# Tile 0 of the feed-forward layer started inside attention 1, and down matmuls that wait by quarter

## The chip, the cores and the metric

The kernel runs on all 8 cores of one Trainium2 chip, each with 2 of 16 sequences; the cores exchange nothing. The time is that of the slowest core in microseconds (us). One core has TensorE (PE, matmuls, with weight loads as PEld), VectorE (DVE), ScalarE (ACT), GpSimd (POOL) and SyncE (SP), which here issues every DMA. Engines run their own instruction streams and meet through semaphores.

## The reference, in short

For x of shape (16, 2048, 1024), one pre-norm transformer layer:

```python
h = layernorm(x)
q = concat(h @ Wq, rope(h @ Wqr)); latent = h @ Wkvd
k = concat(latent @ Wku, rope(h @ Wkr)); v = latent @ Wvu      # 16 heads
p = exp(s - max(s)) / (sum(exp(s - max(s))) + exp(lobo_log))   # s causal, scaled
x = x + (p @ v) @ Wo
h = layernorm(x)
x = x + bitlinear(silu(bitlinear(h, w_gate)) * bitlinear(h, w_up), w_down)
```

`bitlinear` rounds its input per row to 127 steps of the row's largest absolute value, and its weights to -1, 0, 1 times their mean absolute value. The inner width is 4096.

## The kernel before

A core runs five blocks: prologue 0, attention 0, prologue 1, attention 1 (one pair for each of its two sequences) and one feed-forward block for both. At the end of a block every engine has finished and SP has waited for the last stores; the next block's instructions start behind that.

**Attention** (`stage_attention(s)`) is written as a stream of 674 steps, x = 0 to 673. Eight pairs of heads have 80 steps each: in step x TensorE computes one block of row scores (line 823) whose maximum VectorE takes (927), for x up to 639. 26 steps later the transposed scores of the same item are computed (843), ScalarE makes exponentials of them (1019), and 31 steps later the products with V follow (882). When a query block of a head is done (at steps 590, 594, 598, 606, 614, 626, 638, 654 and 670 for the last ones), VectorE divides by the sum (947 to 957) into one of two buffers oS, and SP stores it to the scratch `a_scr` in DRAM (793) two steps later. VectorE's next write to the same oS waits until that store has landed. Queries and keys of the next pair are projected 18 steps behind (209, 216), into PSUM bank 6, up to step 577; the last pair has none, and bank 6 is idle there. Bank 7 has the products, banks 0 to 5 the scores.

Beside this, attention 1 rounds the feed-forward weights piece by piece: SP loads a piece (735), GpSimd scales and rounds it (1139), ScalarE converts it (1058), SP stores it (803). From step 590 SP loads the finished weights back: `wosb` (2 MB, the output projection's, waits for the last query eviction of GpSimd, line 239) at 590, quarters of gate and up (1 MB each) at 602, 614, 626 and at 638 to 654. SP's stream is in order, so a wait in it holds what comes behind.

**Feed-forward** goes over 32 tiles of 128 rows. SP loads a tile's attention rows by a transposing DMA (`aT`, 1191) and its x (1195). TensorE projects them (16 matmuls of 512 columns, psO, 1248), VectorE adds x (1322), takes statistics (1326, 1330), ScalarE takes the root (1300), VectorE normalizes and rounds (1336 to 1367), SP transposes the result (`xqT`, 1202). Then TensorE does gate and up in four quarters (psG, psU, 1271), 128 matmuls a tile; ScalarE applies silu, VectorE multiplies (1377), finds the maximum (1380) and rounds in four quarters (1405, 1409), SP transposes each quarter (`gqT`, 1231), each after the landing of the one before and the first after the down matmuls of the tile before. TensorE does the 64 down matmuls of tile t-1 (psD, 1289) behind the gate and up matmuls of tile t; the last tile's stand alone at the end. The projection of tile t+1 stands behind the first quarter of tile t. For tile 0 all of it up to `xqT` stands ahead of the first gate matmul, in a row.

Of the kernel before, what the change touches and what calls it, by code (L numbers as in the profile page):

```python
# [20 lines left out]
T = 2048  # L21
# [33 lines left out]
def build_program():  # L55
# [82 lines left out]
    with nc.Block() as blk:  # L138
# [14 lines left out]
        def _(vector):  # L153
# [3 lines left out]

    att = ExitStack()
# [14 lines left out]
    QT = [[sb("QT%d%d" % (b, h), [128, T], BF16, att) for h in range(2)]  # L173
          for b in range(2)]
    KT = [[sb("KT%d%d" % (b, h), [128, T], BF16, att) for h in range(2)]
          for b in range(2)]
    qtmp = [sb("qtmp%d" % b, [128, 512], F32, att) for b in range(2)]
    qswp = sb("qswp", [128, 512], F32, att)
    S = pst("S", [128, 4096], F32, att)
# [479 lines left out]
    f_w_in, f_wo_in = sems("f_w_in", 12), sem("f_wo_in")  # L659

    ffn_load = {590 + 12 * i: i for i in range(4)}
# [21 lines left out]
    def stage_attention(s):  # L683
# [43 lines left out]
        with nc.Block() as blk:  # L727
            @blk.sync
            def _(sync):
# [85 lines left out]
            def _(tensor):  # L815
# [72 lines left out]

                def transposed_maxima(p, Q, hd):
# [11 lines left out]
                for x in range(NSTEP):  # L901
# [15 lines left out]
            def _(vector):  # L917
# [71 lines left out]

                if s == 0:  # L990
                    vector.wait_ge(lobo_exp, 1)
                for x in range(NSTEP):
# [13 lines left out]
                    if x in unit_done:  # L1006
                        normalize(*unit_done[x])

            @blk.scalar
            def _(scalar):  # L1010
# [12 lines left out]
                for x in range(NSTEP):  # L1023
# [8 lines left out]
                    if x in maxima_at:  # L1032
# [6 lines left out]
                                  512 * (4 + r % 3)]).then_inc(slot_free, 1)  # L1039
                    if s == 0 and x in next_root:  # L1040
# [105 lines left out]
    for s in range(SEQ):  # L1146
# [8 lines left out]
    f_x_in, f_aT = sems("f_x_in", 2), sems("f_aT", 2)  # L1155
    f_o_ps, f_x2, f_h2 = sem("f_o_ps"), sem("f_x2"), sem("f_h2")
    f_xq, f_xqT = sem("f_xq"), sems("f_xqT", 2)
    f_g_ps, f_u_ps, f_d_ps = sem("f_g_ps"), sem("f_u_ps"), sem("f_d_ps")
    f_gate, f_gup, f_q, f_gT = (sem("f_gate"), sem("f_gup"), sem("f_gupq"),
                                sem("f_gT"))  # L1160
    f_o, f_out = sem("f_o"), sems("f_out", 2)
    f_var, f_std = sem("f_var"), sem("f_std")
    w8d = sb("w8d", [128, 32 * E], FP8, ffn)
    aT = [sb("aT%d" % b, [128, E], BF16, ffn) for b in range(2)]
    xb = [sb("fx%d" % b, [128, E], F32, ffn) for b in range(2)]
    x2 = [sb("x2_%d" % b, [128, E], F32, ffn) for b in range(3)]
    h2 = sb("h2", [128, E], F32, ffn)
    xq = sb("xq", [128, E], BF16, ffn)
    xqT = [sb("xqT%d" % b, [128, E], BF16, ffn) for b in range(2)]
# [5 lines left out]
    fst = sb("fst", [128, 16], F32, ffn)  # L1175
    fmv = sb("fmv", [128, 16], F32, ffn)
    mx = sb("mx", [128, 16], F32, ffn)
    fg = sb("fg", [128, NTILE], F32, ffn)
    fu = sb("fu", [128, NTILE], F32, ffn)
    fd = sb("fd", [128, NTILE], F32, ffn)  # L1180
    psG = pst("psG", [128, 1024], F32, ffn)
    psU = pst("psU", [128, 1024], F32, ffn)
    psD = pst("psD", [128, 1024], F32, ffn)
    psO = pst("psO", [128, 1024], F32, ffn)
    with nc.Block() as blk:
        @blk.sync
        def _(sync):
# [24 lines left out]
            load_tile(0)  # L1212
# [6 lines left out]
            transpose_xq(0)  # L1219
# [22 lines left out]
        def _(tensor):  # L1242
# [12 lines left out]
            tensor.wait_ge(f_wo_in, 16)  # L1255
            project(0)
            for t in range(NTILE + 1):
# [22 lines left out]
                if t > 0:  # L1280
# [16 lines left out]
        def _(scalar):  # L1297
            def root(t):
                scalar.wait_ge(f_var, t + 1)
                scalar.activation(out=fmv[:, 3:4], in_=fmv[:, 1:2],  # L1300
                                  func=AF.Sqrt, bias=epsc[:, 0:1]).then_inc(
                                      f_std, 1)
# [180 lines left out]
```

## Time and profile before

| | us |
|---|---|
| median of 3 runs | 2755.83 |
| the runs | 2755.2, 2755.83, 2988.3 |
| profiled execution, its own time | 2766.86 |
| its span, slowest core (core 4) | 2765.2 |
| spans of the 8 cores | 2744.0 to 2765.2 |

The span runs from the first to the last instruction of the slowest core. The profiled execution's own time is 1.7 us above that span and 11.0 us above the median. In the trace's rows the time in brackets is how long the engine stood idle before an instruction and what ended the wait. PEclk is the clock granted to TensorE, as a share of its full speed.

### The profile page before, as it was taken

To read this page: it belongs to the slowest core of one execution; us is meant where nothing else is said; L and a number is where in the kernel's file an instruction comes from. 1 tells how busy PE (TensorE), PEld (TensorE's weight loads), DVE (VectorE), ACT (ScalarE), POOL (GpSimd) and SP (SyncE) were. 2 spreads that over 40 slices of the span, in tenths; PEclk is the share of its full clock that TensorE was granted. 3 is DMA by queue.
4 is the path that set the end of the run, shared out by engine and by line. 5 is a ranking of instruction groups with operands and counts; after the bars stand their busy time and mean duration, and the time that the engine had idled before them with its cause. 6 is when DMAs were issued, how large, how long until landed. Compare 5 with 4: busy or idle time off the path is not lost.

```text
span 2765.2 us, 55862 instructions; the slowest of 8 cores (2744.0 to 2765.2 us)
## 1 busy us (share of the span) xinstructions
PE 2562.3 (93%) x16578; PEld 1282.4 (46%) x16578; DVE 1772.3 (64%) x3264; ACT 1235.1 (45%) x2026; POOL 610.6 (22%) x1060
## 2 busy tenths in 40 slices
PE   3899899898899999985999999999999999999997
PEld 1355555554455555552444444444444444444443
DVE  5798898884688888882655556455555555554642
ACT  2589888886588888883111111111111111111110
POOL 3444444431466666540000000000000000000000
PEclk9899999999899999998999999999999999999987
DMA  9456456464354554465223222222223232232321
GB/s 243 124 162 177 131 165 179 129 169 81 102 145 140 144 142 141 132 200 172 57 51 68 61 55 61 54 62 54 65 50 69 48 71 52 68 62 54 62 50 31
DMA packets 395807, 282.18 MB, mean 102 GB/s; under 512 B 312064, under 2 KB 353152, under 8 KB 394624
## 3 DMA queue, kind: packets, MB, share of 16 engines
q1 hardware_dynamic: 395520, 278.60, 39.5%
q8 instruction: 150, 2.46, 0.4%
q14 instruction: 137, 1.12, 0.1%
HBM read 175.78 MB, written 44.04 MB: 79 GB/s over the span
## 4 chain that ended last, share of the span: by engine, by line
PE 53%; DMA 1%; DVE 0%; issue 0%; ACT 0%; DVEq 0%; SPq 0%; ACTq 0%
PE psD L1289 16%; PE psG L1271 16%; PE psU L1271 16%; PE psO L1248 4%; DMA gqT<-gupq 0%; DMA xqT<-xq 0%; DMA aT<-a_scr 0%; DVE h L1356 0%; DVE xq L1367 0%; DVE fst L1326 0%; DVE osb L1417 0%; ACT L1300 0%; DVE x L1322 0%; DVE gup L1377 0%; DVE mx L1380 0%
## 5 line engine op out<-in xcount | busy, mean ns | idle before, releaser
L927 DVE TENSOR_REDUCE nmx<-S 128x1 f32<-128x512 f32 (+3 forms) x1280 | 725.5, 605 | 83.2 <-PE S L823 34.9
L1019 ACT ACTIVATE PT<-S 128x512 bf16<-128x512 f32 (+1 forms) x1152 | 604.4, 577 | 109.7 <-PE S L843 63.0
L1312 ACT ACTIVATE gates<-psG,fg 128x1024 f32<-128x1024 f32 x128 | 142.6, 1114 | 1047.5 <-PE psG L1271 1047.1
L823 PE MATMUL S<-KT,QT 96*128 96x512 bf16 (+3 forms) x1280 | 452.6, 357 | 32.8 <-DVE nmx L927 21.8
L1271 PE MATMUL psG<-w8g,xqT 128*128 128x512 fp8e4 x2048 | 468.8, 382 | 14.7 <-DMA xqT<-xq 14.7
L1289 PE MATMUL psD<-w8d,gqT 128*128 128x512 fp8e4 x2048 | 457.6, 385 | 13.0 <-DMA gqT<-gupq 13.0
L1271 PE MATMUL psU<-w8u,xqT 128*128 128x512 fp8e4 x2048 | 466.6, 381 | 0.0
L843 PE MATMUL S<-QT,KT 128*128 128x512 bf16 (+3 forms) x1280 | 430.4, 347 | 37.5 <-ACT PT L1019 35.7
L1377 DVE TENSOR_TENSOR gup<-psU,gates 128x1024 f32<-128x1024 f32 x128 | 156.8, 1225 | 436.4 <-PE psU L1271 436.4
L209 PE MATMUL S<-w8g,w8u 128*128 128x512 bf16 x1024 | 346.6, 380 | 1.2 <-DVE qtmp L224 1.2
L882 PEld LDWEIGHTS S<-V,PT 128*128 128x128 bf16 x4352 | 248.9, 97 | 177.2 <-issue 45.2
L1289 PEld LDWEIGHTS psD<-w8d,gqT 128*128 128x128 bf16 x2048 | 202.7, 99 | 262.8 <-issue 43.8
L1271 PEld LDWEIGHTS psG<-w8g,xqT 128*128 128x128 bf16 x2048 | 201.6, 99 | 261.3 <-issue 29.3
L882 PE MATMUL S<-V,PT 128*128 128x65 bf16 x4352 | 296.6, 193 | 23.3 <-DVE oS L957 22.2
L1271 PEld LDWEIGHTS psU<-w8u,xqT 128*128 128x128 bf16 x2048 | 201.2, 98 | 244.3 <-issue 11.5
L843 PEld LDWEIGHTS S<-QT,KT 128*128 128x128 bf16 x1280 | 124.7, 97 | 115.8 <-issue 69.9
L823 PEld LDWEIGHTS S<-KT,QT 96*128 96x128 bf16 x1280 | 125.4, 98 | 92.2 <-issue 67.3
L239 POOL TENSOR_TENSOR QT<-qtmp,qswp 32x512 bf16<-32x512 f32 x128 | 161.5, 1261 | 19.2 <-POOL QT L237 5.7
L1380 DVE TENSOR_REDUCE mx<-gup 128x1 f32<-128x1024 f32 x128 | 156.2, 1220 | 13.9 <-DVE gup L1377 0.9
L1417 DVE SCALAR_TENSOR_TENSOR osb<-psD,fd,x 128x1024 f32<-128x1024 f32 x32 | 41.1, 1284 | 156.9 <-PE psD L1289 156.9
L234 POOL COPY qswp<-qtmp 32x512 f32<-32x512 f32 x128 | 78.1, 610 | 267.4 <-DVE qtmp L224 260.7
L209 PEld LDWEIGHTS S<-w8g,w8u 128*128 128x128 bf16 x1024 | 98.7, 97 | 82.4 <-issue 10.5
(102 smaller groups left out, 2395.6 us busy)
## 6 DMA issues: line engine op xcount, KB each, us to landing
wr<-wgT SPq DMA_DIRECT2D x64, 512.0 KB, 5.5
wr<-wuT SPq DMA_DIRECT2D x64, 512.0 KB, 4.8
wr<-wdT SPq DMA_DIRECT2D x64, 512.0 KB, 4.8
w8u<-wqp SPq DMA_DIRECT2D x16, 1024.0 KB, 8.3
fx<-x SPq DMA_DIRECT2D x32, 512.0 KB, 5.5
out<-osb SPq DMA_DIRECT2D x32, 512.0 KB, 6.2
w_scr<-w8o SPq DMA_DIRECT2D x96, 128.0 KB, 1.7
xb<-x SPq DMA_DIRECT2D x16, 512.0 KB, 6.1
```

The source lines that it names most:

```text
L209: return tensor.matmul(out=ps, lhsT=wqb[P % 2][:, a:a + 128], rhs=hT[:, T * k + 512 * c:T * k + 512 * (c + 1)], start=(k == 0), stop=(k == 7))
L239: gpsimd.tensor_tensor(q[64:96, cols], tq[64:96, :], qswp[64:96, :], ALU.add).then_inc(q_ev, 1)
L823: mm = tensor.matmul(out=bank(n % 3, w), lhsT=QT[P % 2][hd][0:96, 128 * i:128 * i + 128], rhs=KT[P % 2][hd][0:96, 512 * c:512 * c + w], st ...
L843: mm = tensor.matmul(out=slot(r, c0, c0 + w), lhsT=KT[P % 2][hd][:, 128 * j:128 * j + 128], rhs=QT[P % 2][hd][:, 512 * Q + off: 512 * (Q + ...
L882: mm = tensor.matmul(out=S[:, 3584 + 65 * t:3584 + 65 * t + 65], lhsT=pt(p, Q, hd, j, t), rhs=V3[:, H * j + 2 * p + hd, 0:65], start=(j == ...
L927: vector.tensor_reduce(out=nmx[U % 2][:, a:a + 1], in_=bank(n % 3, w), axis=AX.X, op=ALU.max, negate=True).then_inc(m_max, 1)
L1019: scalar.activation(out=PT[:, a:a + w], in_=slot(r, 0, w), func=AF.Exp).then_inc(slot_free, 1)
L1271: mm = tensor.matmul(out=ps[:, 512 * n:512 * (n + 1)], lhsT=xqT[t % 2][:, 128 * k: 128 * k + 128], rhs=wsb[:, a:a + 512], start=(k == 0), ...
L1289: mm = tensor.matmul(out=psD[:, 512 * n:512 * (n + 1)], lhsT=gqT[:, 128 * k:128 * k + 128], rhs=w8d[:, a:a + 512], start=(k == 0), stop=(k ...
L1312: scalar.activation(out=gates[u % 2][:], in_=psG[:], func=AF.Silu, scale=fg[:, t:t + 1]).then_inc(f_gate, 1)
L1377: vector.tensor_tensor(gup[:, q4], psU[:], gates[u % 2][:], ALU.mult).then_inc(f_gup, 1)
L1380: vown.count(vector.tensor_reduce(out=mx[:, Q:Q + 1], in_=gup[:, q4], axis=AX.X, op=ALU.max, apply_absolute_value=True))
```

## The change

Tile 0's projection, residual, LayerNorm, rounding and both of its transpositions are issued in attention 1, steps 584 to 658. Its tiles lie in a buffer `even` that holds the queries and keys of even pairs, which are no longer needed after pair 6; `h2` shares space with `qtmp`, hence VectorE's wait for `q_ev`. PSUM is one tensor for both layers; psO, psG, psU, psD are its banks 0-1, 2-3, 4-5, 6-7. The load of `wosb` moves from step 590 to 584. The projection of tile 0 runs half by half through bank 6, one matmul a step. In the feed-forward block tile 0's steps are gone, and the down matmuls wait for the transposed quarters one by one.

```diff
+    even = sb("even", [128, 16384], FP8)
+    h2 = sb("h2", [128, E], F32)
...
+    S = pst("S", [128, 4096], F32)
+    psO, psG, psU, psD = (S[:, 1024 * b:1024 * (b + 1)] for b in range(4))
...
+    QT = [[even[:, 4096 * h:4096 * (h + 1)].bitcast(BF16) for h in range(2)],
+          [sb("QT1%d" % h, [128, T], BF16, att) for h in range(2)]]
...
+    qtmp = [h2[:, 512 * b:512 * (b + 1)] for b in range(2)]
...
+    def root(scalar, t):
+        scalar.wait_ge(f_var, t + 1)
+        scalar.activation(out=fmv[:, 3:4], in_=fmv[:, 1:2], func=AF.Sqrt,
+                          bias=epsc[:, 0:1]).then_inc(f_std, 1)
...
-    ffn_load = {590 + 12 * i: i for i in range(4)}
+    ffn_load = {584: 0, 602: 1, 614: 2, 626: 3}
     ffn_load.update({638 + 4 * i: 4 + i for i in range(5)})
...
+                    if s == 1 and x == 590:
+                        sync.wait_ge(slot_full, NSLOT + 1
+                                     + slot_of_key[(NPAIR - 2, 3, 1, 14)])
+                        sync.dma_start_transpose(
+                            out=aT0[:].rearrange("p (k t) -> p k t", k=8),
+                            in_=a_scr[0, 0]).then_inc(f_aT[0], 16)
+                        sync.dma_start(out=fx0[:],
+                                       in_=d["x"][0, 0:128, :]).then_inc(
+                                           f_x_in[0], 16)
+                    if s == 1 and x == 658:
+                        sync.wait_ge(f_xq, 1)
+                        sync.dma_start_transpose(
+                            out=xqT0[:].rearrange("p (k t) -> p k t", k=8),
+                            in_=xq[:]).then_inc(f_xqT[0], 16)
...
+                def first_tile(n, k):
+
+                    if n == 0 and k == 0:
+                        tensor.wait_ge(f_aT[0], 16)
+                        tensor.wait_ge(f_wo_in, 16)
+                        tensor.wait_ge(q_tm, 16 * NPAIR)
+                    if n == 1 and k == 0:
+                        tensor.wait_ge(f_first, 1)
+                    mm = tensor.matmul(
+                        out=bank(6), lhsT=aT0[:, 128 * k:128 * k + 128],
+                        rhs=wosb[:, E * k + 512 * n:E * k + 512 * (n + 1)],
+                        start=(k == 0), stop=(k == 7))
+                    if k == 7:
+                        mm.then_inc((f_first_ps, f_o_ps)[n], 1)
...
+                    if s == 1 and 604 <= x < 612:
+                        first_tile(0, x - 604)
+                    if s == 1 and 616 <= x < 624:
+                        first_tile(1, x - 616)
...
+                def first_tile(n):
+                    half = slice(512 * n, 512 * (n + 1))
+                    if n == 0:
+                        vector.wait_ge(f_x_in[0], 16)
+                    vector.wait_ge((f_first_ps, f_o_ps)[n], 1)
+                    vector.tensor_tensor(
+                        x20[:, half], bank(6), fx0[:, half],
+                        ALU.add).then_inc((f_first, f_x2)[n], 1)
+                    vector.wait_ge((f_first, f_x2)[n], 1)
+                    vown.count(vector.bn_stats(
+                        out=fst[:, 6 * n:6 * n + 6], in_=x20[:, half]))
+                    if n == 1:
+                        vown.settle(vector)
+                        vector.bn_aggr(out=fmv[:, 0:2],
+                                       in_=fst[:, 0:12]).then_inc(f_var, 1)
...
+                    if s == 1 and x in (611, 623):
+                        first_tile((x - 611) // 12)
+                    if s == 1 and x == 645:
+                        vector.wait_ge(q_ev, 16 * NPAIR)
+                        normalized(vector, 0, x20)
+                    if s == 1 and x == 650:
+                        quantized(vector, 0)
...
+                    if s == 1 and x == 642:
+                        root(scalar, 0)
...
-            load_tile(0)
             load_tile(1)
...
-            transpose_xq(0)
...
-            tensor.wait_ge(f_wo_in, 16)
-            project(0)
...
-                    tensor.wait_ge(f_gT, 16 * 4 * t)
                     need(tensor, f_o, t - 1)
                     for k in range(32):
+                        if k % 8 == 0:
+                            tensor.wait_ge(f_gT,
+                                           16 * (4 * (t - 1) + k // 8 + 1))
...
-            root(0)
...
-            residual(0)
-            normalized(0)
-            quantized(0)
```

`normalized(vector, t, x2t)` and `quantized(vector, t)` are the functions of the same names of before, moved out of the block with the tile as an argument.

## Rows read from the trace of the kernel before

**Rows 1.** The page, span and part 1 (busy us, share of the span, instructions).

```profile
span 2765.2 us, 55862 instructions; the slowest of 8 cores (2744.0 to 2765.2 us)
...
PE 2562.3 (93%) x16578; PEld 1282.4 (46%) x16578; DVE 1772.3 (64%) x3264; ACT 1235.1 (45%) x2026; POOL 610.6 (22%) x1060
```

**Rows 2.** Chain of waits around the end of attention 1: start us, us, what.

```profile
1269.33 4.42 DMA aT<-a_scr
...
1281.03 1.30 DVE fst L1326 x2
...
1284.40 0.17 DVE fmv L1336
...
1289.60 3.06 DMA xqT<-xq
...
1292.90 6.44 PE psG L1271 x16
```

**Rows 3.** Timeline of TensorE and SP: start, us, what; last, L1289's wait.

```profile
1421.62 3.62 PE L1271 MATMUL psU<-w8u,xqT 128*128 128x512 fp8e4 x16
...
2729.58 10.79 SPq L1231 DMA_TRANSPOSE gqT<-gupq  x4
...
2742.44 18.29 PE L1289 MATMUL psD<-w8d,gqT 128*128 128x512 fp8e4 x64 [13.05 <-DMA gqT<-gupq]
...
  DMA gqT<-gupq: 13.0, 1
```

**Rows 4.** Windows: length, PE PEld DVE ACT POOL busy, PEclk, DMA share, GB/s.

```profile
2730.50:2732.50 2.00, 0.00 (x0) 0.00 (x0) 0.77 (x1) 0.00 (x0) 0.00 (x0) 0.77 0.89 135
...
2732.50:2733.50 1.00, 0.00 (x0) 0.00 (x0) 0.00 (x0) 0.00 (x0) 0.00 (x0) 0.50 0.00 0
```

**Rows 5.** Landing of L793's stores: the one issued at 1262.6, then all 128.

```profile
DMA to landing us min/median/max: 6.2/6.2/6.2
...
DMA to landing us min/median/max: 1.8/2.5/9.4
```

**Rows 6.** Timeline of SP and TensorE at the entry of attention 1.

```profile
718.60 1.32 SPq L735 DMA_DIRECT2D wr<-wgT  x3
...
719.00 0.26 PE L823 MATMUL S<-KT,QT 96*128 96x128 bf16 x1 [3.22 <-PEq L275]
```

**Rows 7.** Groups by line, from 740 to 1200, last row from 1217 to 1247.3.

```profile
L927 DVE TENSOR_REDUCE nmx<-S 128x1 f32<-128x512 f32 (+3 forms) x551 | 314.3, 605 | 36.3 <-PE S L823 18.5 <-PE S L829 8.5 <-DVE nm L932 0.7
...
L224 DVE TENSOR_TENSOR qtmp<-S,w8u 128x512 f32<-128x512 f32 x55 | 37.7, 685 | 2.5 <-PE S L209 1.5 <-issue 0.4
...
L927 DVE TENSOR_REDUCE nmx<-S 128x1 f32<-128x512 f32 (+3 forms) x41 | 23.5, 634 | 1.2 <-PE S L823 1.0
```

**Rows 8.** Timeline of ScalarE, in attention 0 and in the last tail.

```profile
206.88 1.28 ACT L1043 ACT_TABLE_LOAD   x1
...
208.50 1.28 ACT L1019 ACT_TABLE_LOAD   x1
...
1252.84 8.01 ACT L1019 ACTIVATE PT<-S 128x384 bf16<-128x384 f32 x17
```

**Rows 9.** Timeline of VectorE in the tail.

```profile
1255.43 0.22 DVE L947 TENSOR_SCALAR den<-S,c 128x4 f32<-128x4 f32 x1 [8.06 <-PE S L882]
```

**Rows 10.** Timeline of GpSimd, SP, VectorE around the weight load; last row a window.

```profile
1200.38 1.26 POOL L239 TENSOR_TENSOR QT<-qtmp,qswp 32x512 bf16<-32x512 f32 x1
...
1205.43 0.32 SPq L669 DMA_DIRECT2D wosb<-wo_scr  x1
...
1216.59 0.42 DVE L957 TENSOR_TENSOR oS<-S,den 128x256 bf16<-128x256 f32 x1 [3.25 <-DMA a_scr<-oS]
...
1208.00:1210.00 2.00, 2.00 (x12) 0.89 (x12) 1.79 (x5) 2.00 (x5) 0.00 (x0) 1.00 1.12 375
```

**Rows 11.** Windows in the last pair, and near the kernel's end.

```profile
1217.00:1247.00 30.00, 25.38 (x248) 15.32 (x248) 26.33 (x56) 25.32 (x44) 7.12 (x13) 0.95 0.84 248
...
2650.00:2700.00 50.00, 50.00 (x199) 21.04 (x198) 22.15 (x33) 5.74 (x5) 0.00 (x0) 0.84 0.19 48
```

More of the change, by code:

```diff
@@ L659, in build_program @@
     f_w_in, f_wo_in = sems("f_w_in", 12), sem("f_wo_in")
-    ffn_load = {590 + 12 * i: i for i in range(4)}
+    f_first_ps, f_first = sem("f_first_ps"), sem("f_first_half")
+    f_x_in, f_aT = sems("f_x_in", 2), sems("f_aT", 2)
+    f_o_ps, f_x2, f_h2 = sem("f_o_ps"), sem("f_x2"), sem("f_h2")
+    f_xq, f_xqT = sem("f_xq"), sems("f_xqT", 2)
+    f_g_ps, f_u_ps, f_d_ps = sem("f_g_ps"), sem("f_u_ps"), sem("f_d_ps")
+    f_gate, f_gup, f_q, f_gT = (sem("f_gate"), sem("f_gup"), sem("f_gupq"),
+                                sem("f_gT"))
@@ new lines, in build_program @@
+    f_o, f_out = sem("f_o"), sems("f_out", 2)
+    f_var, f_std = sem("f_var"), sem("f_std")
+    aT0 = even[:, 0:2048].bitcast(BF16)
+    fx0 = even[:, 2048:6144].bitcast(F32)
+    x20 = even[:, 6144:10240].bitcast(F32)
+    xq = even[:, 10240:12288].bitcast(BF16)
+    xqT0 = even[:, 12288:14336].bitcast(BF16)
+    def root(scalar, t):
+        scalar.wait_ge(f_var, t + 1)
+        scalar.activation(out=fmv[:, 3:4], in_=fmv[:, 1:2], func=AF.Sqrt,
+                          bias=epsc[:, 0:1]).then_inc(f_std, 1)
@@ new lines, in normalized @@
+    def normalized(vector, t, x2t):
+        vector.wait_ge(f_std, t + 1)
+        vown.count(vector.reciprocal(fmv[:, 2:3], fmv[:, 3:4]))
+        vown.settle(vector)
+        vown.count(vector.tensor_scalar(
+            out=h2[:], in0=x2t[:], scalar1=fmv[:, 0:1],
+            scalar2=fmv[:, 2:3], op0=ALU.subtract, op1=ALU.mult))
+        vown.settle(vector)
+        vown.count(vector.tensor_reduce(
+            out=fmv[:, 4:5], in_=h2[:], axis=AX.X, op=ALU.max,
+            apply_absolute_value=True))
+        vown.settle(vector)
+        vown.count(vector.tensor_scalar_max(fmv[:, 5:6], fmv[:, 4:5],
+                                            EPS))
+        vown.settle(vector)
+        vown.count(vector.reciprocal(fmv[:, 6:7], fmv[:, 5:6]))
+        vown.settle(vector)
+        vown.count(vector.tensor_scalar_mul(fmv[:, 7:8], fmv[:, 6:7],
+                                            127.0))
@@ new lines, in quantized @@
+    def quantized(vector, t):
+        vown.settle(vector)
+        vown.count(vector.tensor_scalar(
+            out=h2[:], in0=h2[:], scalar1=fmv[:, 7:8], scalar2=MAGIC,
+            op0=ALU.mult, op1=ALU.add))
+        vown.count(vector.tensor_scalar(
+            out=fg[:, t:t + 1], in0=fmv[:, 5:6], scalar1=mw[:, 0:1],
+            scalar2=1.0 / 127.0, op0=ALU.mult, op1=ALU.mult))
+        vown.count(vector.tensor_scalar(
+            out=fu[:, t:t + 1], in0=fmv[:, 5:6], scalar1=mw[:, 1:2],
+            scalar2=1.0 / 127.0, op0=ALU.mult, op1=ALU.mult))
+        vown.settle(vector)
+        need(vector, f_xqT[(t - 1) % 2], 16 * ((t - 1) // 2 + 1))
+        vector.tensor_scalar(
+            out=xq[:], in0=h2[:], scalar1=MAGIC, scalar2=None,
+            op0=ALU.subtract).then_inc(f_xq, 1)
@@ L1154, in build_program @@
     ffn = ExitStack()
[L1155 to L1162, printed above, removed]
-    w8d = sb("w8d", [128, 32 * E], FP8, ffn)
[L1164 to L1169, printed above, removed]
+    w8d = sb("w8d", [128, 32 * E], FP8, ffn)
+    aT = [aT0, sb("aT1", [128, E], BF16, ffn)]
+    xb = [fx0, sb("fx1", [128, E], F32, ffn)]
+    x2 = [x20] + [sb("x2_%d" % b, [128, E], F32, ffn) for b in range(1, 3)]
+    xqT = [xqT0, sb("xqT1", [128, E], BF16, ffn)]
     gates = [sb("gates%d" % b, [128, 1024], F32, ffn) for b in range(2)]
@@ L1307, in _ @@
                     if Q == 2 and t + 1 < NTILE:
-                        root(t + 1)
+                        root(scalar, t + 1)
                     u = 4 * t + Q
```

67 lines of the change are left out of this document (10 added, 57 removed).

## The prediction

> **What bounds the kernel now.** Start with the span and the busy shares: TensorE works 93% of a 2765.2 us span [rows 1]. A change of order can only gain where TensorE waits. The chain of waits around the end of attention 1 shows the first such place: from SP's first transfer of the feed-forward block at 1269.33 us to the first gate matmul at 1292.90 us lie 23.57 us, in which the chain runs through one transfer, the output projection of tile 0, its LayerNorm and rounding on VectorE, and a second transfer [rows 2]. The timeline of the end shows the second: the last tile's 64 down matmuls stand 13.05 us waiting for four transpositions, though the transpositions are issued in a row from 2729.58 [rows 3]. The rest of the feed-forward stage is TensorE back to back, 16 matmuls of 512 columns in 3.62 us [rows 3], and the change leaves its work as it is. So the sum is made from these two gaps, less what the moved work costs inside attention 1.
>
> **The end: down matmuls by quarter.** SP issues the four transpositions one after the other, each behind the landing of the one before; the four took from 2729.58 to the start at 2742.44, 3.2 us each [rows 3]. With a wait per 8 of the 32 values of k, the first 16 matmuls can start at 2729.58 + 3.2 = 2732.8, the quarters landing at 2736.0, 2739.2 and 2742.4. The 64 took 18.29 us [rows 3], which includes a slow start; a quarter is 4.6 us on average, more than the 3.2 of a transposition, so after the first none is waited for. The granted clock had fallen to 0.50 (1.2 GHz) in the stretch from 2732.5 [rows 4], so I let the early start pay the same slow start: end at 2732.8 + 18.3 = 2751.1 instead of 2760.7. **Gain 9.7.** Bounds: 6.9 if the slow start lasts as much longer as it did for tile 0's first gate matmuls (6.44 - 3.62 = 2.8 us [rows 2, 3]); 13.5 if there is none (4 x 3.62 = 14.5 instead of 18.3). The 3 added waits in each of the other 31 tiles cost nothing: TensorE's wait for these transpositions sums to 13.0 us over the kernel, in one time [rows 3], so in the other tiles they landed long before; without that cover each would cost its 3.2 us.
>
> **The transition.** In the code, tile 0's projection (16 matmuls), residual, statistics, LayerNorm, rounding and both transpositions go ahead of the block. The block then opens on the gate matmuls. What has to be over before it is attention's last output store, which SP waits for. Before, that store was issued at 1262.6 and took 6.2 us to land, to 1268.8; the block's SP began 0.5 us later [rows 2, 5]. At the entry of attention 1, SP starts at 718.60 and TensorE at 719.00 [rows 6]: TensorE follows SP by 0.4 us. So with attention's end where it was, gates would start at 1269.7, a gain of 23.2. Against this stand the parts below.
>
> **(a) The slice on TensorE and VectorE in the last pair.** Added at steps 604 to 623: 16 matmuls, 3.62 us [rows 3]; on VectorE two half residual adds, like the 0.685 us product from the same PSUM bank, two bn_stats, 1.30 us for both, and a small aggregation: 2.9 us with it [rows 2, 7]. How much of it is seen? Pairs with projections took 460 us for 551 steps, 0.835 us each; the last pair 30.3 us for 41, 0.74 each [rows 7]. 55 query products came with these steps, 27.5 groups of 18 matmuls, two VectorE products and two ScalarE copies: 551 x 0.095 = 52 us, or 1.9 us a group against 18/16 x 3.62 = 4.1 us of matmuls and 1.4 us of VectorE. By matmuls the slice is 0.9 of a group (1.7 us), by VectorE two groups (3.8 us). I take 2.9, VectorE being the busiest of the three there, 26.33 of 30 us [rows 11]. Bounds: 1.7, and everything visible in turn, 3.6 + 2.9 = 6.5.
>
> **(b) The square root on ScalarE at step 642.** It is wedged between exponentials. The same thing stands in attention 0: a table load at 206.88, the root, a table load back that ends at 209.78: 2.9 us [rows 8]. In the tail ScalarE runs 17 exponentials without a gap from 1252.84 for 8.01 us [rows 8], and TensorE feeds on these. So all of it is seen: **2.9**; low bound 2.4, if the 16% that ScalarE idled in the last pair [rows 11] hide their share; a gain is excluded, as work is added to a busy engine. The row shows the root starting straight behind its load (206.88 + 1.28). The Trainium skill, "ScalarE: Activation LUTs", section "What ACT_TABLE_LOAD costs", states that a drain of 1.38 us comes with every 1.28 us load, 2.66 us a switch; by that the step would cost 5.6 and the forecast be 2.7 us longer. The trace disagrees here, and I go by it.
>
> **(c) VectorE's LayerNorm and rounding at steps 645 and 650** (from 1284.40 to the transfer's issue at 1289.60, 5.2 us [rows 2]) cost nothing: the row maxima end at step 640 and VectorE then waits 8.06 us for the next unit's products [rows 9]. Without that cover, the 5.2 would delay that unit's store.
>
> **(d) Transfers moved past SP's queue.** The 2 MB load of the output weights moves from step 590 (issued 1205.43) to step 584, where it waits for the last query eviction, over at 1201.64 [rows 10]: 3.8 us earlier. Behind it now come the transposition of the attention rows and 512 KB of x. VectorE's output write had stood 3.25 us for a store behind that load [rows 10]. The transfers run at 375 GB/s there, so x is 1.4 us; a transposition fills the DMA engines for 0.89 of a 2 us stretch, 1.8 us [rows 4]. 3.8 earlier, 3.2 more: **gain 0.5**. Bounds: gain 3.25 (stall gone), loss 3.2 (load not earlier). TensorE needs both at step 604, later than the stalled write at step 598: hidden by the same stall.
>
> **(e) The transposition of the rounded tile and the last store.** Attention's end comes 2.9 + 2.9 - 0.5 = 5.3 us later: store issued at 1267.9. SP has to issue the transposition at step 658 ahead of it, by then the rounded tile is ready (about 1257). Its 1.8 us of transfer come ahead of the store in a queue that landed the last store at 1268.8 [rows 5]. With the median landing of 2.5 us for such stores [rows 5] plus 1 for the backlog it lands at 1271.4, SP goes on at 1271.9, gates start at 1272.3. **Gain of the transition: 1292.9 - 1272.3 = 20.6.** Bounds: all costs low (1.7 + 2.4 - 3.25 = 0.9 later, 6.2 to land as before), 1270.6, gain 22.3; all high (6.5 + 2.9 + 3.2 = 12.6 later, 6.2 to land), 1282.3, gain 10.6.
>
> **(f) Tile 0's own 34 us.** TensorE has again stood idle some 5 us, more than it took at the end for the clock to fall [rows 3, 4], so the first 16 gate matmuls cost 6.44 again and not 3.62 [rows 2, 3]: no change. Projection of tile 1 needs its transposed rows 10 us after the start; such transfers landed in 4.4 us [rows 2]. The down weights load beside tile 0 and are wanted in tile 1. Nothing.
>
> **Sum.** 20.6 + 9.7 = 30.3 us. On the profiled execution's 2766.9 that is 2736.6; the median of the runs is 11.0 below the profiled one, so **2725.5**.
>
> **Rivals.**
> - **Attention pays more** (22%): the extra PSUM bank hand-overs in the last pair stall VectorE and TensorE in turn, each cost is fully visible. For it: ScalarE, VectorE and TensorE are each 84 to 88% busy there [rows 11], so little slack. Against: idle of 12% on the busiest. Gain 10.6 + 9.7 = 20.3, so 2735.5.
> - **The stall at the output store vanishes** (13%) and the other costs are low, with no slow start at the end: 22.3 + 13.5 = 35.8, 2720. Against: as many bytes as before stand ahead of that store, and more.
> - **The change does not do what it says** (5%): the transfers that the early work stands on land late. A store took up to 9.4 us in a full queue [rows 5]; if the attention rows come that late for step 604, and the rounded tile's transposition, issued at about 1267.9, lands 9.4 later and so 5 after the gates could start, 30.3 - 9.4 - 5 = 16 is left, 2740.
> - **Slower: the clock.** From 2650 to 2700 TensorE was granted 0.84 on average, busy throughout [rows 11]. If removing the idle stretch brings that level earlier, each 100 us of matmuls costs 100 x (1/0.84 - 1) = 19 us more; from 160 us more at that level the gain is gone. At 180 us, 2760. I give it 4%. The Trainium skill, "TensorE: Matmul & The Clock Gate", Part 1, names such a level, 13/16 of the clock, which a die takes once three of its cores run dense matmuls and holds while the load lasts. By that rule the stage would run low throughout; here eight cores run it, and 130 us into it 16 matmuls still took 3.62 us [rows 3].
>
> The forecast's own case holds 56%. 80% of the chance lies from 2711 to 2743: the upper end takes in the rivals with costly attention, the lower one the vanished stall, and both the some 5 us by which runs differ. 2% of this kernel, about what a measurement can tell from no change, is 55 us; only a clock freer than before on top of the vanished stall (3 of its 13%) or one held low for 450 us (2 of the 4%) reaches it. Faster by over 2%: 3%; within 2%: 95%; slower: 2%.
>
> **What would show it.** Right: first gate matmul near 1272, straight behind SP's first transfer; the last tile's first wait 3.2 us, no further waits at the quarters; two table loads in the exponentials near 1250; the last 64 matmuls still some 18 us. Wrong in (a) or (b): last normalization not 5 us later. Wrong in (d): VectorE's wait for a store near 1213 gone or over 5 us. Wrong in (e): TensorE waiting for the transposed tile after the block's start.

## The result, and the profile after

The changed kernel takes 2724.62 us (median of 4 runs, 2723.8 to 2727.8) against 2755.83 us: ratio 0.9894, 95% interval 0.9879 to 0.9908, a gain of 1.06%, or 29 us; the medians differ by 31.2 us. 2725.5 was forecast. In some executions of these kernels the cores of one die were granted a lower clock; the ratios leave those executions out (all but one of the kernel before, 2779.5 us, which is in the ratio of e1_quarter and widens it), and the profile of e9_best, where die 0 was so, is read on die 1.

The page after, span and part 1 (busy us, share of the span, instructions):

```profile
span 2722.3 us, 55966 instructions; the slowest of 8 cores (2713.7 to 2722.3 us)
...
PE 2545.8 (94%) x16578; PEld 1280.5 (47%) x16578; DVE 1771.9 (65%) x3265; ACT 1237.5 (45%) x2027; POOL 610.5 (22%) x1060
```

The work is the same as in [rows 1]; the idle time went. The profiled spans differ by 42.9 us, more than the medians. Part of that is not the change's: before's slowest core ran at 0.84 of the clock near its end [rows 11], which the profiled core after does not do. (Cores 4 and 5 were granted 0.81 there from about 2660 us on, the other six 1.00.) So I compare stretches, averaged over the 8 cores of each profile. The means are worked out from each core's timeline; "output write" is VectorE's write of oS, ahead of its store (line 957 before, 1055 after), the row maxima end where the reduction behind the last of them starts (932 and 1030).

| mean of 8 cores, us | before | after |
|---|---|---|
| VectorE's longest wait for a store in the last pair | 2.8 | 3.0 |
| 7th-last output write to the end of the row maxima | 31.6 | 35.3 |
| from there to the last output write (the tail) | 15.6 | 18.2 |
| last output write to first gate matmul | 29.4 | 4.7 |
| first gate matmul to the last tile's first down matmul | 1436.6 (6 cores at full clock) | 1426.7 |
| the last 64 down matmuls | 16.6 (the same 6 cores, 16.0 to 16.9) | 15.2 |

So attention 1 ends 3.7 + 2.5 + 0.2 = 6.4 us later and the block opens 24.7 us sooner behind it: 18.3 us from the transition. The end gives 9.9 + 1.4 = 11.3. Together 29.6, between the 29 us of the ratio and the 31.2 of the medians; runs of one kernel differ by more than what is left.

**The transition.** Timeline after, core 4 (start us, us, engine, line, operation, count, in brackets the wait before it), SP, VectorE, ScalarE and TensorE:

```profile
1253.18 1.28 ACT L685 ACT_TABLE_LOAD   x1
1254.48 0.29 ACT L685 ACTIVATE fmv<-fmv,epsc 128x1 f32<-128x1 f32 x1
1254.79 1.28 ACT L1140 ACT_TABLE_LOAD   x1
...
1256.83 0.59 PE L922 MATMUL S<-QT,KT 128*128 128x512 bf16 x1 [3.02 <-ACT PT L1140]
...
1259.30 0.69 DVE L721 TENSOR_SCALAR even<-h 128x1024 bf16<-128x1024 f32 x1
1259.34 2.98 SPq L741 DMA_DIRECT2D w8u<-w_scr  x1
...
1263.30 0.22 DVE L1045 TENSOR_SCALAR den<-S,c 128x4 f32<-128x4 f32 x1 [3.31 <-PE S L961]
...
1264.47 0.64 SPq L872 DMA_DIRECT2D a_scr<-oS  x1
...
1265.21 5.89 SPq L820 DMA_TRANSPOSE even<-even  x1
...
1269.95 0.42 DVE L1055 TENSOR_TENSOR oS<-S,den 128x256 bf16<-128x256 f32 x1 [0.17 <-DVE den L1051]
1271.20 0.52 SPq L872 DMA_DIRECT2D a_scr<-oS  x1
1275.01 1.24 SPq L1296 DMA_TRANSPOSE aT<-a_scr  x1
1275.30 5.73 PE L1372 MATMUL S<-w8g,even 128*128 128x512 fp8e4 x16 [6.21 <-PEq L792]
```

Read it from below. The gate matmuls start 0.29 us behind SP's first instruction of the block, much as in [rows 6]. SP had waited for the last store, issued at 1271.20. That store's data were there at 1270.37, but SP was still issuing the transposition of the rounded tile: 5.89 us for an instruction that took 1.24 us a little later, at 1275.01. The issue took long on every core (4.29 to 5.89 us), but it made the store late on three of the eight only, by 0.2, 0.8 (this core) and 2.4 us; on the others the store went out 0.1 us behind its data. Higher up stand the two table loads around the root. VectorE has the rounded tile at 1259.99 and then still waits 3.31 us for a product: its LayerNorm cost nothing.

**The load that should have shortened a stall.** Timeline after, same columns, SP and VectorE:

```profile
1201.49 0.32 SPq L734 DMA_DIRECT2D wosb<-wo_scr  x1
...
1205.06 4.71 SPq L812 DMA_TRANSPOSE even<-a_scr  x1
...
1209.74 0.42 DVE L1055 TENSOR_TENSOR oS<-S,den 128x256 bf16<-128x256 f32 x1 [0.17 <-DVE den L1051]
1209.81 1.02 SPq L815 DMA_DIRECT2D even<-x  x1
1210.93 0.39 SPq L872 DMA_DIRECT2D a_scr<-oS  x1
...
1216.78 0.42 DVE L1055 TENSOR_TENSOR oS<-S,den 128x256 bf16<-128x256 f32 x1 [3.77 <-DMA a_scr<-oS]
```

The 2 MB load goes out 3.94 us earlier than in [rows 10], as forecast. But SP then spends 4.71 us on issuing the transposition of the attention rows, and the output store whose data VectorE wrote from 1206.48 to 1206.90 is issued at 1210.93. VectorE waits 3.77 us, against 3.25 before. Over the eight cores SP was held for 2.58 to 4.84 us here, and VectorE's wait was 1.8 to 4.2 us (before 2.4 to 3.4): not shorter, and by its mean not clearly longer.

**The end.** Timeline of SP and TensorE:

```profile
2698.89 10.60 SPq L1334 DMA_TRANSPOSE gqT<-gupq  x4
...
2702.09 15.66 PE L1392 MATMUL S<-w8d,gqT 128*128 128x512 fp8e4 x64 [3.38 <-DMA gqT<-gupq]
```

Windows behind it (length, PE PEld DVE ACT POOL busy, PEclk, DMA share, GB/s):

```profile
2702.00:2704.00 2.00, 1.91 (x7) 0.83 (x8) 0.00 (x0) 0.00 (x0) 0.00 (x0) 0.75 0.43 81
2704.00:2706.00 2.00, 2.00 (x6) 0.72 (x5) 0.00 (x0) 0.00 (x0) 0.00 (x0) 0.50 0.28 50
2706.00:2712.00 6.00, 6.00 (x29) 2.66 (x28) 0.00 (x0) 0.00 (x0) 0.00 (x0) 0.97 0.74 101
```

Waits of the down matmuls' line 1392 for the transpositions, over the whole kernel (us, times):

```profile
  DMA gqT<-gupq: 3.4, 1
```

The matmuls start 3.20 us behind the first of the four transpositions, in place of 12.86 [rows 3], and no quarter behind it is waited for: one wait in the whole kernel. The clock fell here too, but the matmuls were already running: 0.75 in the first two microseconds, 0.50 in the next two, then 0.97. On two of the eight cores the 64 matmuls took 14.0 us, with no slow stretch.

### The profile page after: what moved, and what is told of

Read it like the earlier page. It is cut to its first block, busy times and chain, and to the rows that moved or that the text cites. A ratio compares the mean times of both kernels' runs of the same rounds, so it can differ in the third digit from the quotient of the medians.

```text
span 2722.3 us, 55966 instructions; the slowest of 8 cores (2713.7 to 2722.3 us)
## 1 busy us (share of the span) xinstructions
PE 2545.8 (94%) x16578; PEld 1280.5 (47%) x16578; DVE 1771.9 (65%) x3265; ACT 1237.5 (45%) x2027; POOL 610.5 (22%) x1060
## 4 chain that ended last, share of the span: by engine, by line
PE 53%; DMA 0%; DVE 0%; issue 0%; DVEq 0%; SPq 0%
PE S L1372 32%; PE S L1392 16%; PE S L1351 4%; DMA xqT<-even 0%; DMA gqT<-gupq 0%; DVE osb L1475 0%; DVE gup L1435 0%; DVE mx L1438 0%; DVE h L710 0%; DVE even L721 0%; DVE fu L716 0%; DVE fg L713 0%; DVEq L118 0%; DVEq L103 0%; SPq L103 0%
## 5 line engine op out<-in xcount | busy, mean ns | idle before, releaser
L1392 PE MATMUL S<-w8d,gqT 128*128 128x512 fp8e4 x2048 | 448.9, 380 | 3.4 <-DMA gqT<-gupq 3.4
L1392 PEld LDWEIGHTS S<-w8d,gqT 128*128 128x128 bf16 x2048 | 200.8, 98 | 246.5 <-issue 6.0
L902 PE MATMUL S<-even 96*128 96x512 bf16 (+3 forms) x640 | 228.2, 362 | 20.8 <-DVE nmx L1025 11.2
L1372 PE MATMUL S<-w8g,even 128*128 128x512 fp8e4 x1024 | 233.6, 381 | 6.2 <-PEq L792 6.2
L922 PE MATMUL S<-QT,KT 128*128 128x512 bf16 (+3 forms) x640 | 217.1, 351 | 22.7 <-ACT PT L1140 21.6
L902 PE MATMUL S<-KT,QT 96*128 96x512 bf16 (+3 forms) x640 | 223.4, 350 | 13.9 <-DVE nmx L1025 12.3
L1372 PE MATMUL S<-w8g,xqT 128*128 128x512 fp8e4 x1024 | 231.5, 379 | 1.6 <-DMA xqT<-even 1.6
L1372 PE MATMUL S<-w8u,even 128*128 128x512 fp8e4 x1024 | 231.5, 379 | 0.0
L1372 PE MATMUL S<-w8u,xqT 128*128 128x512 fp8e4 x1024 | 231.5, 379 | 0.0
L922 PE MATMUL S<-even 128*128 128x512 bf16 (+3 forms) x640 | 214.6, 346 | 15.7 <-ACT PT L1140 15.3
```

What stands on the lines that cost most here:

```text
L902: mm = tensor.matmul(out=bank(n % 3, w), lhsT=QT[P % 2][hd][0:96, 128 * i:128 * i + 128], rhs=KT[P % 2][hd][0:96, 512 * c:512 * c + w], st ...
L922: mm = tensor.matmul(out=slot(r, c0, c0 + w), lhsT=KT[P % 2][hd][:, 128 * j:128 * j + 128], rhs=QT[P % 2][hd][:, 512 * Q + off: 512 * (Q + ...
L1372: mm = tensor.matmul(out=ps[:, 512 * n:512 * (n + 1)], lhsT=xqT[t % 2][:, 128 * k: 128 * k + 128], rhs=wsb[:, a:a + 512], start=(k == 0), ...
L1392: mm = tensor.matmul(out=psD[:, 512 * n:512 * (n + 1)], lhsT=gqT[:, 128 * k:128 * k + 128], rhs=w8d[:, a:a + 512], start=(k == 0), stop=(k ...
```

## The experiments

Ratios are to the kernel before. Stretches are means over the 8 cores, as in the table above.

### The two halves alone

**e1_quarter** is the kernel before with the waits by quarter; **e2_tile0** is the changed kernel with the one wait back:

```diff
+                    tensor.wait_ge(f_gT, 16 * 4 * t)
                     need(tensor, f_o, t - 1)
                     for k in range(32):
-                        if k % 8 == 0:
-                            tensor.wait_ge(f_gT,
-                                           16 * (4 * (t - 1) + k // 8 + 1))
```

> The kernel before with the waits by quarter alone. Theory A (the two halves of the change add up, each by its own gap): the last tile's down matmuls start 3.2 to 3.4 us after the first transposition instead of 13.05, and 9.7 us are gained, ratio 0.9965. If the shorter idle stretch also shortens the slow start (15.66 us for the 64 matmuls in the changed kernel against 18.29), 12 us, 0.9956. Theory B (the waits by quarter disturb the other 31 tiles, or buy nothing since TensorE then waits at each quarter): 0.998 or above, and waits for the transposed quarters in more than one place.

> The changed kernel with the one wait for all four quarters back. Theory A: only the transition's gain is left, 17.6 us by the two traces (gates at 1275.3 instead of 1292.9), ratio 0.9936, and the last tile waits 13 us again. Theory B (the 13 us by which the feed-forward stage itself was shorter in the profile of the changed kernel belong to the change, not to the clock): 30 us, 0.989.

e1: 0.9944 [0.9897, 0.9991], four runs of 2743.3 to 2746.7 (mean 2744.8). e2: 0.9925 [0.9896, 0.9954], three of 2735.5 to 2736.2 (mean 2735.7). The kernel before had four of 2753.7 to 2756.9 beside them (mean 2755.5), and the 2779.5 that e1's ratio also counts. Against the four, the halves give 10.7 and 19.8 us by the means, 30.5 together: they add up, as theory A had it, and e1's gain is nearer to the 9.7 forecast than its ratio (15 us) says. e1's last wait on TensorE, timeline, against 13.05 in [rows 3]:

```profile
2723.82 15.66 PE L1291 MATMUL psD<-w8d,gqT 128*128 128x512 fp8e4 x64 [3.44 <-DMA gqT<-gupq]
```

e1's stretch from the first gate matmul to the last down matmuls is 1427.0 us, e2's 1436.3, as in the kernel after (1426.7) and before (1436.6): this part of the gain comes with the waits alone.

### What the slice in the last pair costs

**e4_mmout** keeps 4 of tile 0's 16 projection matmuls; **e5_stats** moves its statistics from steps 611 and 623 to step 640, where VectorE has time:

```diff
+                    if 0 < k < 7:
+                        return
                     mm = tensor.matmul(
```

```diff
-                    vown.count(vector.bn_stats(
-                        out=fst[:, 6 * n:6 * n + 6], in_=x20[:, half]))
...
+                    if s == 1 and x == 640:
+                        first_stats()
```

> The changed kernel with 12 of the 16 projection matmuls of tile 0 left out in the last pair (so tile 0's sum is partial); VectorE's two adds and statistics stay. Between the stalled output write and the end of the row maxima the changed kernel took 35.3 us, the one before 30.6, 4.7 more. Theory A (VectorE's 2.9 us and the hand-overs of bank 6 are what is seen): 34.5 us or more is left. Theory B (TensorE's matmuls are what is seen): back to 32.5 or less.

> The changed kernel with the two statistics and their aggregation for tile 0 moved from steps 611 and 623 to step 640, behind the last row maximum; matmuls and residual adds stay. From the seventh output write before the last one to the end of the row maxima the kernel before took 31.6 us (mean of the cores), the changed one 35.3, and 34.4 with 12 of 16 matmuls left out. Theory A (VectorE's time is seen one for one): the 1.6 us of statistics disappear, 33.7. Theory B (the hand-over of bank 6 is what costs, VectorE standing still for TensorE's last matmul of each half): 34.8 or more is left.

From the 7th-last output write to the end of the maxima: after 35.3 us, e4 34.4, e5 33.5 (before 31.6), from one profile each. Twelve matmuls less, 2.7 us of TensorE by [rows 3], bring 0.9; statistics moved, 1.6 us of VectorE, bring 1.8, of which the tail behind gives back 0.6 (18.8 instead of 18.2), since they now stand there. So at these steps VectorE's added work is seen in full, and that of TensorE by about a third. The times, 2728.76 for e4 and 2721.22 for e5, are single executions and show nothing alone. VectorE's added instructions in that pair, groups of after between 1217 and 1247 (busy us, mean ns, idle before):

```profile
L1097 DVE BATCH_NORM_STATS2 fst<-even 128x6 f32<-128x512 f32 x2 | 1.4, 694 | 0.2
L1093 DVE TENSOR_TENSOR even<-S,even 128x512 f32<-128x512 f32 x2 | 1.4, 686 | 0.0
```

With the aggregation these are 3.0 us. Add a third of 3.62 us of matmuls and it is 4.2; 3.7 were measured. VectorE's busy time in the stretch says the same directly: 26.9 us before and 30.0 after, by the mean of the cores, so 3.1 of the 3.7 us are its work and 0.6 are waits.

### The root between the exponentials

**e3_rootlate** takes the root behind the last exponential. Rounding to 127 steps does not need it, since the root's factor falls out of the rounded values; it only enters the tile's scales:

```diff
-                    if s == 1 and x == 642:
+                    if s == 1 and x == NSTEP - 1:
                         root(scalar, 0)
...
+                    if s == 1 and x == NSTEP - 1:
+                        first_scales(vector)
```

> The changed kernel with tile 0's square root behind the last exponential of attention 1; the rounded values do not need it, since the row's largest value cancels it, and only the two scales are formed afterwards. No table load stands between exponentials. Theory A (each of the 2.9 us of the loads and the root is seen by attention's end): last output write 2.9 to 3.0 us after that of row maxima's end is what is lost, so the write comes 3 us earlier than in the changed kernel, 3 us gained, ratio 0.9883. Theory B (the end of the block is set by transfers and not by ScalarE): last write 3 us earlier, first gate matmul under 1 us earlier.

2727.75, ratio 0.9895 [0.9873, 0.9918]: no gain, as theory B had it. The tail did get 2.4 us shorter (18.2 to 15.8), but the stretch from the last output write to the gates grew from 4.7 to 7.0. SP, VectorE and TensorE in e3's timeline:

```profile
1263.73 3.52 SPq L893 DMA_DIRECT2D a_scr<-oS  x1
...
1267.36 6.10 SPq L841 DMA_TRANSPOSE even<-even  x1
...
1267.79 0.42 DVE L1076 TENSOR_TENSOR oS<-S,den 128x256 bf16<-128x256 f32 x1 [0.17 <-DVE den L1072]
1273.56 0.51 SPq L893 DMA_DIRECT2D a_scr<-oS  x1
...
1277.10 4.96 PE L1395 MATMUL S<-w8g,even 128*128 128x512 fp8e4 x16 [10.16 <-PEq L813]
```

The last store's data are there at 1268.21, and SP gets to it 5.35 us later, after 6.10 us of issuing the transposition. By the mean of the cores the store is issued 2.7 us behind its data, against 0.5 in the changed kernel: that is the loss. Here, what compute gives in the tail is lost to SP.

### Who opens the block

**e8_lateloads** issues the last two 1 MB weight loads (steps 650, 654) in the feed-forward block. **e7_nowait** lets the block open without waiting for the last output stores; tile 1's transposition waits for them instead:

```diff
-    ffn_load.update({638 + 4 * i: 4 + i for i in range(5)})
+    ffn_load.update({638 + 4 * i: 4 + i for i in range(3)})
```

```diff
-                for b in range(2):
-                    sync.wait_ge(o_out[b], 16 * 4 * NPAIR * (s + 1))
                 if s == 0:
+                    for b in range(2):
+                        sync.wait_ge(o_out[b], 16 * 4 * NPAIR)
...
+                if t == NST:
+                    for b in range(2):
+                        sync.wait_ge(o_out[b], 16 * 4 * NPAIR * 2)
```

> The changed kernel in which attention 1 does not end with the wait for its last output stores; the feed-forward block waits for them before it loads the first tile of the second sequence. The output buffers lie outside the block for that. In the changed kernel the first gate matmul came 4.7 us (mean of the cores) behind the start of the last output write. Theory A (the landing of the last store, 3.3 us, sets the opening of the block): 1.5 to 2 us, 3 us gained, ratio 0.988 against the kernel before. Theory B (the transposed tile lands no earlier than the last store, being in the same queue): TensorE then waits for that transposition, and under 1.5 us are gained.

> The changed kernel with the last two weight loads (1 MB each, the fourth quarters of gate and up, wanted only 21 us into tile 0) moved from steps 650 and 654 into the feed-forward block, ahead of the down weights. Theory A (SP stands 5 to 6 us in issuing the transposition of the rounded tile because the transfer queue is full of these loads, and the last store waits behind it on SP): the issue falls to 1.3 us, the last store is issued at once, and the block opens 1 to 2 us earlier relative to attention's last write. Theory B (the transposition is slow to issue by itself there, as it reads what VectorE has just written): nothing changes at the opening, and the moved loads cost time in tile 0.

e8's timeline, SP and TensorE:

```profile
1268.63 1.28 SPq L820 DMA_TRANSPOSE even<-even  x1
...
1274.20 0.39 SPq L872 DMA_DIRECT2D a_scr<-oS  x1
1276.50 1.24 SPq L1296 DMA_TRANSPOSE aT<-a_scr  x1
1276.80 5.08 PE L1374 MATMUL S<-w8g,even 128*128 128x512 fp8e4 x16 [3.95 <-PEq L792]
```

The same transposition now takes 1.28 us to issue, the store goes out when its data are there (VectorE ended at 1274.12), and the stretch to the gates falls from 4.7 to 3.1 us. So it was the two loads ahead of it that held SP (theory A). Of the 1.6 us, SP's later issue of the last store was only 0.4 by the mean of the cores (0.5 us behind the data in the changed kernel, 0.1 here); the other 1.2 are the store landing sooner, 2.3 us from its issue to SP's next instruction in place of 3.5. In the time (2725.59; 0.9891 [0.9872, 0.9911]) 1.6 us cannot be told from none.

e7's timeline, SP and TensorE:

```profile
1265.77 5.20 SPq L821 DMA_TRANSPOSE even<-even  x1
...
1272.02 1.26 SPq L1300 DMA_TRANSPOSE aT<-a_scr  x1
...
1274.46 6.09 PE L1376 MATMUL S<-w8g,even 128*128 128x512 fp8e4 x16 [5.36 <-DMA even<-even]
```

On this core the last output write stands at 1269.95, as in the rows of after. SP opens the block 3 us sooner than there (1275.01), and TensorE then stands 5.36 us for the transposed tile itself: 4.6 us to the gates instead of 4.7, and 0.9897 [0.9877, 0.9917]. Both late transfers hang behind the same loads, so taking one wait away leaves the other (theory B).

### The order of the transfers at step 590

**e6_order**, and the same kernel timed as **e10_order3**: the two transfers go from step 590 to 601, behind the output stores that stood behind them, and the slice runs 8 steps later.

```diff
-                    if s == 1 and x == 590:
+                    if s == 1 and x == 601:
...
-                    if s == 1 and 604 <= x < 612:
-                        first_tile(0, x - 604)
+                    if s == 1 and 612 <= x < 620:
+                        first_tile(0, x - 612)
```

> The changed kernel with the transposition of the attention rows and the load of x issued at step 601 instead of 590, behind the stalled store and its successor, and the slice on TensorE and VectorE 8 steps later. The load of the output weights stays early, at step 584. Theory A (those two transfers in front of the store gave back what the earlier weight load had won): VectorE's wait for that store, 3.0 us on average over the cores before and after, falls under 1 us. Theory B (the weight load itself is what the store waits for, wherever it is issued): it stays near 3.

> The kernel of e6_order again, now timed beside the kernel before: the transfers of tile 0 at step 601 and the slice 8 steps later. By the profile of its one look the stalled store's wait fell from 3.0 to 0.6 us and the stretch to the end of the row maxima from 35.3 to 33.5. Theory A (both are saved, 4 us): ratio 0.9875 to 0.988. Theory B (the queue at the block's opening takes it back, as with the root): 0.989 to 0.990, as the changed kernel.

Timeline of SP and VectorE in e6:

```profile
1206.73 0.39 SPq L872 DMA_DIRECT2D a_scr<-oS  x1
...
1210.00 0.39 SPq L872 DMA_DIRECT2D a_scr<-oS  x1
...
1213.52 0.42 DVE L1055 TENSOR_TENSOR oS<-S,den 128x256 bf16<-128x256 f32 x1 [0.75 <-DMA a_scr<-oS]
```

The store goes out at 1206.73 instead of 1210.93; VectorE's wait is 0.6 us on average instead of 3.0, and the stretch behind it with the slice takes 33.5 instead of 35.3 us, though all of the slice's work is still in it. Windows over that stretch, to the last maximum's own end: core 2 after, then cores 0 and 2 of e6 (columns as above):

```profile
1210.87:1245.72 34.85, 29.54 (x264) 16.94 (x265) 29.95 (x61) 26.23 (x45) 7.12 (x13) 0.90 0.76 216
...
1208.94:1241.67 32.73, 27.86 (x276) 16.27 (x274) 29.80 (x61) 26.86 (x47) 7.55 (x14) 1.00 0.92 268
...
1213.52:1247.82 34.30, 28.60 (x268) 17.04 (x274) 29.97 (x61) 26.54 (x47) 8.01 (x14) 0.95 0.86 236
```

VectorE is busy for the same 29.8 to 30.0 us in all three; what differs are its waits, and with them the clock. On the four cores of e6 where VectorE waited 0.4 us or less for the store, the clock stayed at 1.00 and the stretch took 32.7 us; on the four where it waited 0.8 to 1.8 us, 0.95 and 33.9 to 34.3; on all eight of the changed kernel, with 1.8 to 4.2 us, 0.87 to 0.90 and 34.8 to 35.8. So within one kernel a stalled store costs over 1 us more in the stretch behind it, in which TensorE runs slower. What the 8 later steps bring beside that is not separated.

Timed, it is 0.9868 [0.9850, 0.9885], median 2721.83, e6's one execution 2717.79; the profile of e10 shows the same wait (0.6) and stretch (33.3). That is 0.0026 below the changed kernel, 7 us by the ratios, 2.8 by the medians (2724.62); 2.4 + 1.8 = 4.2 are seen in the stretches. The intervals overlap, so the time alone does not show the gain; the wait does. Its ratio is just below the range of theory A.

### All of it

**e9_best** has e6's order, e5's statistics at 640, e3's late root, e7's opening and e8's loads.

> All five edits together on the changed kernel: transfers of tile 0 behind the stalled store and the slice 8 steps later, statistics at step 640, the square root behind the last exponential, no wait for the last stores at the end of attention 1, the last two weight loads in the feed-forward block. Theory A (each edit frees its own piece, and the store's landing that ate the root's 3 us is gone too): wait for the store 0.6 instead of 3.0, row maxima 31.9 instead of 35.3, the tail 15.8 instead of 18.2, last output write to first gate matmul 1.5 instead of 4.7: 11 us under the changed kernel, 2713, ratio 0.985. Theory B (the last two pieces lie on the same path, so that only one of them counts): 2716 to 2719, ratio 0.987.

0.9857 [0.9836, 0.9878]; the two runs behind it took 2718.41 and 2719.01. Spans of its profile's die 1, by core:

```profile
core 4: 2708.3 us, clock 0.991
core 5: 2704.2 us, clock 0.991
core 6: 2707.1 us, clock 0.989
core 7: 2710.8 us, clock 0.990
```

Timeline of its core 5, SP and TensorE:

```profile
1250.73 1.26 SPq L842 DMA_TRANSPOSE even<-even  x1
...
1256.25 0.39 SPq L894 DMA_DIRECT2D a_scr<-oS  x1
1257.48 1.23 SPq L1328 DMA_TRANSPOSE aT<-a_scr  x1
1257.77 5.30 PE L1406 MATMUL S<-w8g,even 128*128 128x512 fp8e4 x16 [2.88 <-PEq L814]
```

Together the edits do what each alone could not: SP issues at once, the table loads are out of TensorE's way, and gates start 2.0 us behind the last output write (1255.74) on every core of this die, against 4.7. By the means of the four cores the wait for the store is 0.5 us instead of 3.0, the stretch to the row maxima 32.6 instead of 35.3, the tail 15.7 instead of 18.2: with the opening some 10 us, near the 11 of theory A. In the time it is 5.9 us below the changed kernel by the medians (2718.7 against 2724.6, in theory B's range) and 10 by the ratios. Its ratio is the lowest of the kernels timed beside the one before, 1.4% below it. Its interval ends at 0.9878, where the changed kernel's begins at 0.9879; it rests on two runs.

## Where the prediction was right and where it was wrong

**The time** came out at 2724.6 against 2725.5, in the range. Its two halves did not: the transition was put at 20.6 us and gave 18.3, the end at 9.7 and gave 11.3. They miss in opposite directions, so that the sum is this near is luck.

**The step that failed in the sum: SP's time for issuing, in (d) and (e).** The forecast priced a moved transposition by its bytes (1.8 us of the DMA engines) and by its landing. The time for which SP itself is held while it issues one behind queued loads was put at nothing, without a reason. The runs showed 2.58 to 4.84 us for the first and 4.29 to 5.89 us for the second on the eight cores, where 1.3 us is enough once the loads are out of the way (e6, e8). So the stall, forecast 0.5 us shorter, did not get shorter; the queued loads cost 1.6 us at the block's opening (e8); and the root's time, once saved, was lost again to SP (e3).

**The sizes.** Of the 2.3 us that the transition lacks, 1.1 are attention's end: 0.8 more for the slice, 0.7 for the stall, 0.4 less for the root. The other 1.2 are the choice of core 4 as the case: before, it stood 30.8 us from the last output write to the gates, and the mean of the cores is 29.4; the opening after came out 0.2 better than forecast.

**The chances failed too.** They took 2% as about what a measurement of this kernel can tell from no change. The interval of this comparison is 0.9879 to 0.9908, 0.15% to either side: a thirteenth of 2%, and a seventh of the gain. By it a gain of 1.1%, the forecast's own, is plainly a faster kernel. The rows at hand spoke against 2%: two of the three runs of before were 0.6 us apart, and every forecast case but the clock's lay 16 us or more below them. From these rows, a measurably faster kernel should have been forecast with some 0.95.

**(a) The slice**, 2.9 us: 3.7, a term too small. The choice of VectorE as the engine that sets the pace was right (e5), and the price that the prediction had worked out for it, 3.8, was nearer than the 2.9 it took. What TensorE adds on top, about 1 us by e4, had no term.

**(b) The root**, 2.9 us: 2.5 on average and 3.0 on core 4, with the mechanism as forecast. The Trainium skill, "ScalarE: Activation LUTs", section "What ACT_TABLE_LOAD costs", adds a drain of 1.38 us to the load at each switch; the trace disagrees: root 0.02 us behind its load, and 2.89 us from the first load's start to the second's end. What was left out is that these 2.5 us were worth nothing by then (e3): once they are taken away, SP is the later of the two. Step (b) took it for granted that what delays the exponentials delays the gates.

**(c) LayerNorm on VectorE**, nothing: right, with 3.31 us to spare.

**(d) The transfers past SP's queue**, gain 0.5 us: the wait was 0.2 longer on average, less than the cores differ. The load did go 3.9 us earlier. On core 4 the store was then issued 4.0 us behind its data (1210.93 against 1206.90), as SP was held for 4.71. e6 takes the bytes and the hold out of the store's way together, so how much of the wait each was is not shown.

**(e) The last store**, to land 1271.4 and gates at 1272.3: gates at 1275.3 on core 4. The store was issued at 1271.20 instead of 1267.9. Of these 3.3 us, 2.5 are attention's end, whose data were there at 1270.37: on this core the slice cost 4.7 us, the stall 0.5 more than before. 0.8 are the same missing term, SP still issuing the transposition (0.4 by the mean of the cores). From the issue to the gates it was 4.1 us where 4.4 were forecast. Averaged over the cores, e8 shows what the queued loads cost there in all: 1.6 us.

**(f) Tile 0's own time**, unchanged: right within 1 us: the first 16 gates 5.73 instead of 6.44 [rows 2], and 1.6 us of waiting for tile 1's `xqT`, where it was 1.4 before.

**The end**, 9.7: start and quarters as forecast. The slow start was expected as long as before, and was shorter: 15.2 for 16.6 us on average. The clock fell after the start, as the windows show, so less of the work lay in the slow stretch. The 18.29 us that the prediction took as work with a slow start also held the 0.81 of core 4, which cost it some 1.7 us against the six cores at full clock.

**The rivals.** Attention paid more than the forecast's value (6.4 instead of 5.3 us), far from the 15.3 us of the rival. The stall did not vanish, nor did a transfer come so late that TensorE stood for it. The clock did not come down: the window that stood at 0.84 before [rows 11] reads

```profile
2650.00:2700.00 50.00, 48.71 (x226) 21.92 (x224) 21.85 (x28) 4.46 (x4) 0.00 (x0) 1.00 0.14 32
```

The Trainium skill, "TensorE: Matmul & The Clock Gate", Part 1, has a die fall to 13/16 once three of its cores run dense matmuls. Here eight did for over 1400 us, the granted clock was 1.00 from 1300 to 2690 us on core 4, and the mean over the whole profile was 0.986 to 0.988 on every core; the trace disagrees. In the kernel before, 0.81 did stand, but on two cores of a die and for the last 100 us only.

## What to carry to other kernels

Price a transfer three times: its bytes, its landing, and the time for which its issuing engine is held when loads of megabytes are queued ahead of it. The third delays everything behind it in program order, so small urgent stores go first and big loads that nobody needs yet go last. Ahead of the chances, read from the repeated runs how fine a difference can be told; and when two terms of a sum can miss in opposite directions, look at each by itself, in a stretch of its own.

## What was not expected of the hardware

Issuing one DMA transposition of 128 x 1024 bf16 held SP for 1.2 to 1.3 us with little queued. In the changed kernel it held SP for 2.58 to 4.84 us behind the 2 MB load and for 4.29 to 5.89 behind 1 MB loads, over the eight cores; the most in any run was 7.34 (e7). With two 1 MB loads taken away it was 1.26 to 1.29 on all eight (e8), and moved 11 steps further behind the 2 MB load, 1.25 to 1.27 (e6). A plain store showed it as well: 3.52 us in e3 instead of 0.39.

In the middle of attention the clock fell behind a wait for the exponentials. Windows of after around the root, columns as above:

```profile
1250.00:1256.00 6.00, 2.66 (x34) 1.82 (x33) 2.83 (x8) 5.95 (x9) 1.90 (x5) 0.98 0.93 226
1256.00:1262.00 6.00, 4.50 (x39) 3.13 (x40) 3.38 (x8) 5.51 (x11) 0.00 (x0) 0.50 0.96 266
```

TensorE stood 3.02 us for the exponentials and was then granted 0.50, 1.2 GHz, for 6 us. Taking the root away (e3) gave 2.4 us in this stretch and took 2.3 at the block's opening, so in this kernel the root cost nothing in the end.
